# Output stage and routing of a Mamba block with routed experts: two stages in turn, or one pipeline over blocks

## The chip, the cores and the metric

The kernel runs on one core of one Trainium2 chip. The metric is the device time of one execution in microseconds (us). A core has five queues of instructions: PE (TensorE, matmuls), ACT (ScalarE), DVE (VectorE), POOL (GpSimd) and SP (SyncE, which here issues every DMA). Each works through its own list in order and waits on semaphores for the others.

## What is computed

A layer over 16 sequences of 256 tokens with 256 features (4096 tokens). The part that the change touches is this, cut from the reference:

```python
Y = Y * jax.nn.silu(gate)                       # 512 channels, gate = layernorm(x) @ W_gate.T
x = x + Y @ W_out.T                             # output projection and residual
x2 = _layernorm(x)
gate_logits = jnp.einsum('bsd,ed->bse', x2, gate_w)          # 8 experts
topw, sel = jax.lax.top_k(gate_logits, 2)
topw = jax.nn.softmax(topw, axis=1)             # over the 256 tokens of a sequence
```

Ahead of it come a layernorm, a projection, a convolution and a state-space mixer over 32 heads, which give Y. Behind it come the experts (an MLP shared by all, with a low-rank part for each expert), weighted by topw and added to x.

## The kernel before, in words

The program is a row of stages: load and moments, values, decay, mixer, output stage (`stage_mixer_out`, L819), routing (`stage_route`, L976), experts (`stage_experts`, L1240). A stage begins when all engines have ended the one ahead. Tokens are cut into 8 blocks of 512 (`NBLK`, `BLK`), a block into 4 tiles of 128. Every matmul is done in three passes (`three_passes`, L71): each operand is held as a rounded high part and a low part (names in `_h` and `_l`), so ScalarE copies to the high part and VectorE subtracts for the low part.

**Output stage**, by slots n: TensorE computes the gate of block n (4 channel tiles `ct`, 6 matmuls each, into 4 PSUM banks `ps_g`), then the output projection of block n-1 (48 matmuls into `ps_o`). ScalarE takes the Silu of each gate tile (`sg`, L924), POOL multiplies Y by it in `yb` (L944), ScalarE copies to `u_h` (L929), VectorE subtracts to `u_l` (L957). The projection of a block waits for all four `u_l` of it (L901). VectorE adds x (L964) and takes the moments (`bn_stats`, L970). x lies in SBUF for all 32 tiles and is also stored to x1 in HBM. At the end the moments of all tiles become mean and rstd (L88 to L100).

**Routing**, by slots n: VectorE normalises block n+1 (L1140), TensorE turns it by 8 transposes into `ps_t` (two sets of banks, L1069), ScalarE copies to `x2h` (L1117), VectorE subtracts to `x2l` (L1152), both go to HBM; TensorE computes the logits of block n-1 (6 matmuls, L1079) and, after ScalarE's copy to `lgT` (L1122), turns those of block n-2 (L1086). The experts' weights are loaded in the same stage and split on ScalarE and POOL (class `Weights`, L811 and L816) into tiles that lie over `xh` and `xl`, the inputs of the gate, which nobody reads any more. After the last block, VectorE takes the two highest logits of all 32 tiles (L1165 to L1187), and the softmax follows (L1192 to L1198).

The order is written out by hand in each engine's function: `slots` calls `slot(n, k)` for two blocks, then in a hardware loop, then for the last. What is fixed by it is the order on each queue; when something starts is set by its waits.

## Time and profile before

| | us |
|---|---|
| median of 3 runs | 2055.07 (2054.79 to 2062.38) |
| the profiled execution, its own time | 2063.75 |
| its span, first to last instruction | 2062.0 |
| TensorE busy in the span | 1905.9 (92%) |
| VectorE, POOL, ScalarE busy | 1521.6, 1228.2, 1083.5 |
| granted TensorE clock, mean over the span | 0.962 |

All times below are counted from the span's start. A timeline row gives the start, the duration, the engine, the line, the operation, what it writes and reads, how many such instructions in a row, and in brackets how long the engine had been idle before it and what ended that. TensorE's matmuls overlap, so the spacing of their starts tells more than their durations. The granted clock has two levels: 1.00 is 2.4 GHz and 0.50 is 1.2 GHz.

### The profile page before, as it was taken

The numbers are of one execution on the slowest core, as the hardware profiler recorded it, in microseconds if no ns is written. First come the engines' busy times: TensorE is split into PE (matmuls) and PEld (weight loads), VectorE is DVE, ScalarE is ACT, GpSimd is POOL, SyncE is SP. The second block draws the span as 40 slices with busy tenths as digits, with TensorE's granted clock in tenths as the row PEclk, the third lists the DMA queues.
The fourth block names the chain that finished last, engine by engine and source line by source line (L and its number), as shares of the span: only waits on it lengthen the run. The fifth ranks groups of instructions, "written<-read, shape, count | busy, mean of one in ns | idle before, by whom it ended". The sixth has DMA issues, their size and how long they took to land. (4 is left out here: it accounts for less than half of the span.)

```text
span 2062.0 us, 33808 instructions
## 1 busy us (share of the span) xinstructions
PE 1905.9 (92%) x11718; PEld 1682.1 (82%) x11718; DVE 1521.6 (74%) x2468; ACT 1083.5 (53%) x1881; POOL 1228.2 (60%) x1730
## 2 busy tenths in 40 slices
PE   3773999999999999999999999999896599999997
PEld 3772888888888888888888888888795488888886
DVE  5995778778778778778778778777456387777775
ACT  3664556566566656656556556565433243333332
POOL 2553666666666666666666666665444176666664
PEclk9886999999999999999999999999997799999998
DMA  3335334333334233333343443440656411111210
GB/s 105 122 133 159 94 73 95 87 75 85 85 78 81 86 81 74 89 85 74 88 85 73 90 85 71 71 85 14 166 158 234 126 38 60 58 59 57 60 38 21
DMA packets 138565, 180.34 MB, mean 87 GB/s; under 512 B 43665, under 2 KB 83889, under 8 KB 138417
## 3 DMA queue, kind: packets, MB, share of 16 engines
q1 hardware_dynamic: 138416, 178.44, 35.0%
q8 instruction: 84, 1.38, 0.3%
q14 instruction: 65, 0.52, 0.1%
HBM read 135.64 MB, written 42.76 MB: 87 GB/s over the span
## 5 line engine op out<-in xcount | busy, mean ns | idle before, releaser
L604 POOL TENSOR_SCALAR mix_dec<-mix_cum,c_cumT 128x256 f32<-128x256 f32 (+1 forms) x1024 | 417.3, 428 | 397.3 <-DVE mix_ps_c L770 388.9
L644 PE MATMUL mix_ps_c<-mix_bc 128*128 128x128 f32 (+1 forms) x3072 | 547.9, 271 | 1.5 <-DVE mix_m_l L779 1.1
L762 DVE TENSOR_TENSOR mix_bc<-mix_ps_p,mix_bc 128x512 fp32r<-128x512 f32 x512 | 346.8, 687 | 191.3 <-ACT mix_bc L725 124.0
L644 PEld LDWEIGHTS mix_ps_c<-mix_bc 128*128 128x128 f32 x3072 | 459.6, 190 | 19.0 <-issue 3.2
L732 ACT ACTIVATE mix_m_h<-mix_ps_c 128x384 fp32r<-128x384 f32 x512 | 249.5, 492 | 412.2 <-DVE mix_ps_c L770 411.9
L73 PE MATMUL mix_ps_p<-m_xh,mix_w_h 128*128 128x512 f32 x1024 | 400.7, 391 | 14.6 <-DVE mix_w_l L739 10.7
L74 PE MATMUL mix_ps_p<-m_xl,mix_w_h 128*128 128x512 f32 x1024 | 400.8, 391 | 0.0
L75 PE MATMUL mix_ps_p<-m_xh,mix_w_l 128*128 128x512 f32 x1024 | 400.4, 391 | 0.0
L610 POOL TENSOR_TENSOR mix_dec<-mix_dec,mix_mask 128x512 f32<-128x512 f32 x256 | 332.2, 1298 | 21.3
L770 DVE TENSOR_TENSOR mix_ps_c<-mix_ps_c,mix_dec 128x384 f32<-128x384 f32 x512 | 283.9, 560 | 66.6 <-PE mix_ps_c L644 66.0
L779 DVE TENSOR_TENSOR mix_m_l<-mix_ps_c,mix_m_h 128x384 fp32r<-128x384 f32 x512 | 274.1, 549 | 22.4 <-ACT mix_m_h L732 4.7
L657 PE MATMUL mix_ps_y<-mix_m_h,mix_vp 128*128 128x256 f32 (+1 forms) x1024 | 283.7, 277 | 1.0 <-DVE mix_m_l L779 1.0
L654 PE MATMUL mix_ps_y<-mix_m_l,mix_vp 128*64 128x256 f32 (+1 forms) x1024 | 259.1, 253 | 0.0
L1548 POOL TENSOR_TENSOR ffn_ch_f<-ffn_ch_f,ffn_wbc 128x512 f32<-128x512 f32 (+1 forms) x96 | 160.0, 1670 | 136.9 <-DVE ffn_ch_f L1617 130.3
L73 PEld LDWEIGHTS mix_ps_p<-m_xh,mix_w_h 128*128 128x128 f32 x1024 | 193.2, 189 | 47.1 <-issue 11.3
L75 PEld LDWEIGHTS mix_ps_p<-m_xh,mix_w_l 128*128 128x128 f32 x1024 | 192.8, 188 | 41.2
L74 PEld LDWEIGHTS mix_ps_p<-m_xl,mix_w_h 128*128 128x128 f32 x1024 | 193.0, 188 | 31.3
L723 ACT ACTIVATE mix_dec<-mix_dec 128x768 f32<-128x768 f32 x256 | 214.4, 838 | 5.2 <-POOL mix_dec L610 5.2
L657 PEld LDWEIGHTS mix_ps_y<-mix_m_h,mix_vp 128*128 128x128 f32 x1024 | 192.4, 188 | 11.5 <-DVE mix_m_l L779 1.2
L721 ACT ACTIVATE mix_bc<-mix_ps_p 128x512 fp32r<-128x512 f32 x256 | 153.6, 600 | 82.8 <-PE mix_ps_p L75 79.1
L725 ACT ACTIVATE mix_bc<-mix_ps_p 128x512 fp32r<-128x512 f32 x256 | 153.2, 598 | 0.1
L654 PEld LDWEIGHTS mix_ps_y<-mix_m_l,mix_vp 128*64 128x64 f32 x1024 | 139.9, 137 | 0.0
(239 smaller groups left out, 3251.4 us busy)
## 6 DMA issues: line engine op xcount, KB each, us to landing
mix_cum<-cum_scratch SPq DMA_DIRECT2D x64, 1024.0 KB, 9.2
vT_scratch<-e_vs SPq DMA_DIRECT2D x16, 512.0 KB, 3.0
val_scratch<-e_vtok SPq DMA_DIRECT2D x16, 512.0 KB, 2.7
mix_w_raw<-w_bc SPq DMA_DIRECT2D x32, 256.0 KB, 4.4
mix_vst<-val_scratch SPq DMA_DIRECT2D x128, 64.0 KB, 6.9
mix_vT<-vT_scratch SPq DMA_DIRECT2D x64, 128.0 KB, 2.9
y_scratch<-mix_yst SPq DMA_DIRECT2D x64, 128.0 KB, 2.5
out_yb<-y_scratch SPq DMA_DIRECT2D x64, 128.0 KB, 2.9
```

Of the source, the lines that this page charges most:

```text
L73: pe.matmul(out, wh, xh, start=start, stop=False, skip_group_check=skip)
L74: pe.matmul(out, wh, xl, start=False, stop=False, skip_group_check=skip)
L75: return pe.matmul(out, wl, xh, start=False, stop=stop, skip_group_check=skip)
L604: last = pool.tensor_scalar(dec[t % 3][:, s, c * SEQ:c * SEQ + w], cum[i % 3][:, j, s * SEQ + c * P:(s + 1) * SEQ], ncumT[:, tile, g * GH ...
L610: pool.tensor_tensor(tri, tri, mask[:].unsqueeze(1).unsqueeze(1).broadcast_to([P, 2, 2, P]), ALU.add).then_inc(msk_done, 1)
L644: return pe.matmul(ps_c[:, s, c * SEQ:c * SEQ + SEQ - c * P], bc[t % 2][:, keys, 0, own], bc[t % 2][:, queries, 1, seen], start=c == 1 and ...
L654: return pe.matmul(ps_y[0:GCH, seen], vp[o][:, s * CPS + c, j, 0, :], m_l[t % 2][:, s, mine], start=False, stop=(j == GH - 1 and s == 1 an ...
L657: return pe.matmul(ps_y[:, seen], vp[o][:, s * CPS + c, j, :, :].rearrange("p h q -> p (h q)"), m_h[t % 2][:, s, mine], start=(j == 0 and ...
L732: act.activation(m_h[(t - 1) % 2][:, s, :], ps_c[:, s, 0:LW], ACT.Copy).then_inc(mh_done, 1)
L762: v.tensor_tensor(bc[t % 2][:, 1, b, :], ps_p[(2 * t + b) % PB][:], f32(bc[t % 2][:, 0, b, :]), ALU.subtract).then_inc(bl_done, 1)
L770: v.tensor_tensor(ps_c[:, s, 0:LW], ps_c[:, s, 0:LW], dec[(t - 1) % 3][:, s, :], ALU.mult).then_inc(mt_done, 1)
L779: v.tensor_tensor(m_l[(t - 1) % 2][:, s, :], ps_c[:, s, 0:LW], f32(m_h[(t - 1) % 2][:, s, :]), ALU.subtract).then_inc(ml_done, 1)
```

## The change

`stage_mixer_out` and `stage_route` become one stage, `stage_back`. It walks over steps s = 0 to 10 without a hardware loop. In step s TensorE does the output projection of block s-1, the gate of block s, the logits of block s-3, the turning of those logits, and the turning of block s-2. ScalarE takes the root for block s-2, the four Silus of block s, the copy to `lgT` of block s-3, the four copies to `u_h` of block s, and x2h of block s-2. VectorE does x2l(s-3), the normalising of s-2, residual and moments of s-1 (now per block), and the four `u_l` of s.

PSUM has 8 banks: the gate has now two of them instead of four, `ps_t` one set instead of two; `sg`, `x2h`, `x2l`, `xn` and `lgT` have fewer buffers, and x is held for two blocks. The experts' weights are loaded in step 2, split by ScalarE in steps 7 to 9 and by POOL after its last multiplication. The choice of the two highest logits and the softmax are cut into three parts: blocks 0 to 3 (after step 7's work), 4 and 5 (in step 10), 6 and 7 (at the end).

```diff
@@ stage_mixer_out and stage_route are removed, stage_back is new @@
-def stage_mixer_out(nc, d, keep):
-def stage_route(nc, d, keep, expert_weights):
+def stage_back(nc, d, keep, expert_items):
...
+        out_w = Weights(sc, "wo", [("out", wo_h, wo_l, [((al, al, al), d["w_out"])])])
+        route_w = Weights(sc, "wr", [("route", wr_h, wr_l, [((al, al, slice(0, E)), d["w_route"])])])
+        expert_w = Weights(sc, "we", expert_items)
...
+        sg = [sc.sb(f"sg{k}", [P, BLK]) for k in range(2)]
...
+        xn = sc.sb("xn", [P, TPB, DM])
+        x2h, x2l = (sc.sb(n, [P, KT, BLK], F32R) for n in ("x2h", "x2l"))
...
+        PARTS = ((0, 4), (4, 6), (6, 8))
...
+        ps_g = [sc.bank(f"ps_g{k}") for k in range(2)]
+        ps_o = [sc.bank(f"ps_o{b}") for b in range(2)]
+        ps_t = [sc.bank(f"ps_t{kt}") for kt in range(KT)]
+        ps_l, ps_lt = sc.bank("ps_l"), sc.bank("ps_lt")
...
+        LASTSTEP = NBLK + 3
...
+            def load_x(n):
+                k = n % 2
+                at_least(sp, xn_ready, n - 1)
+                at_least(sp, x1_out[k], 16 * (n // 2))
+                sp.dma_start(x_sb[k][:], x_view[:, n * TPB:(n + 1) * TPB, :]).then_inc(x_in[k], 16)
...
+            load_y(0)
+            out_w.load(sp)
+            load_x(0)
+            sp.dma_start(ident[:], d["ident"]).then_inc(small_in, 16)
+            sp.dma_start(rank[:], d["rank"]).then_inc(small_in, 16)
+            route_w.load(sp)
+            for s in range(LASTSTEP + 1):
+                if live(s + 1):
+                    load_y(s + 1)
+                if s == 0:
+                    load_x(1)
+                if s == 2:
+                    expert_w.load(sp)
+                if live(s - 2):
+                    m = s - 2
+                    sp.wait_ge(x_done, 2 * (m + 1))
+                    sp.dma_start(d["x1"][:, m * TPB:(m + 1) * TPB, :], x_sb[m % 2][:]).then_inc(x1_out[m % 2], 16)
+                    if live(s):
+                        load_x(s)
+                if live(s - 3):
+                    m = s - 3
+                    sp.wait_ge(hi_done, m + 1)
+                    sp.dma_start(d["x2h"][m], f32(x2h[:])).then_inc(x2_out, 16)
+                    sp.wait_ge(lo_done, m + 1)
+                    sp.dma_start(d["x2l"][m], f32(x2l[:])).then_inc(x2_out, 16)
+            for p in range(len(PARTS)):
+                store_part(p)
+            sp.wait_ge(x2_out, 32 * NBLK)
+            for k in range(2):
+                sp.wait_ge(x1_out[k], 16 * (NBLK // 2))
+            sp.wait_ge(out, 16 * (4 + 2 * len(PARTS)))
...
+        @block.tensor
+        def _(pe):
+            def gate(n):
+                cols = slice(n * BLK, (n + 1) * BLK)
+                for ct in range(CT):
+                    at_least(pe, sg_done, CT * n + ct - 1)
+                    for kt in range(KT):
+                        last = three_passes(pe, ps_g[ct % 2][:], wg_h[:, kt, ct * P:(ct + 1) * P],
+                                            wg_l[:, kt, ct * P:(ct + 1) * P], xh[:, kt, cols], xl[:, kt, cols],
+                                            kt == 0, kt == KT - 1)
...
+            def turn_part(p):
+                a, b = PARTS[p]
+                pe.wait_ge(sg_done, CT * NBLK)
+                at_least(pe, soft_exp, p)
+                pe.wait_ge(top_done, 2 * (p + 1))
+                for c in range(CPS):
+                    last = pe.transpose(ps_g[0][0:4 * (b - a), c * P:(c + 1) * P],
+                                        top[p][:, c, :, :].rearrange("p r s -> p (r s)"), ident[:])
+                last.then_inc(topT_done, 1)
+                at_least(pe, hot_copied, p)
+                pe.wait_ge(hot_done, 2 * (p + 1))
+                for g in range(a // 2, b // 2):
+                    last = pe.transpose(ps_g[1][:, (g - a // 2) * P:(g - a // 2 + 1) * P],
+                                        hot[:, g * 8:(g + 1) * 8, :, :].rearrange("p t r e -> p (t r e)"), ident[:])
+                last.then_inc(hotT_done, 1)
+            for s in range(LASTSTEP):
+                if live(s - 1):
+                    project_out(s - 1)
+                if live(s):
+                    gate(s)
+                if live(s - 3):
+                    logits(s - 3)
+                if s == NBLK:
+                    turn_part(0)
+                if live(s - 3):
+                    turn_logits(s - 3)
+                if live(s - 2):
+                    turn(s - 2)
+            turn_part(1)
+            turn_part(2)
+        @block.scalar
+        def _(act):
+            out_w.split_hi(act)
+            route_w.split_hi(act)
+            def soften(p):
+                a, b = PARTS[p]
+                act.wait_ge(mx_done, p + 1)
+                act.activation(soft[p][:], ps_g[0][0:4 * (b - a), 0:SEQ], ACT.Exp, bias=mx[p][:, 0:1],
+                               accum_out=tot[p][:, 0:1]).then_inc(soft_exp, 1)
+                act.wait_ge(hotT_done, p + 1)
+                act.activation(hotT[:, a // 2:b // 2, :].rearrange("p b l -> p (b l)"), ps_g[1][:, 0:(b - a) // 2 * P],
+                               ACT.Copy).then_inc(hot_copied, 1)
+            for s in range(LASTSTEP):
+                if live(s - 2):
+                    act.wait_ge(var_ready, s - 1)
+                    act.activation(rstd[s % 2][:], rstd[s % 2][:], ACT.Sqrt).then_inc(root_done, 1)
+                if live(s):
+                    for ct in range(CT):
+                        act.wait_ge(g_done, CT * s + ct + 1)
+                        at_least(act, u_done, CT * s + ct - 1)
+                        act.activation(sg[ct % 2][:], ps_g[ct % 2][:], ACT.Silu).then_inc(sg_done, 1)
+                if live(s - 3):
+                    act.wait_ge(l_done, s - 2)
+                    at_least(act, lt_done, s - 3)
+                    act.activation(lgT[:], ps_l[:], ACT.Copy).then_inc(lT_done, 1)
+                if live(s):
+                    at_least(act, o_done, 2 * (s - 1))
+                    for ct in range(CT):
+                        act.wait_ge(u_done, CT * s + ct + 1)
+                        act.activation(u_h[s % 2][:, ct, :], yb[s % 2][:, ct, :], ACT.Copy).then_inc(uh_done, 1)
+                if live(s - 2):
+                    m = s - 2
+                    act.wait_ge(tr_done, m + 1)
+                    at_least(act, l_done, m)
+                    at_least(act, x2_out, 32 * m)
+                    for kt in range(KT):
+                        last = act.activation(x2h[:, kt, :], ps_t[kt][:], ACT.Copy)
+                    last.then_inc(hi_done, 1)
+                if s == NBLK - 1:
+                    expert_w.split_hi(act, 0, 4)
+                if s == NBLK:
+                    soften(0)
+                    expert_w.split_hi(act, 4, 6)
+                if s == NBLK + 1:
+                    expert_w.split_hi(act, 6, None)
+            soften(1)
+            soften(2)
+        @block.gpsimd
+        def _(pool):
+            out_w.zero(pool)
+            route_w.zero(pool)
+            expert_w.zero(pool)
+            for s in range(NBLK):
+                k = s % 2
+                pool.wait_ge(y_in[k], 128 * (s // 2 + 1))
+                for ct in range(CT):
+                    pool.wait_ge(sg_done, CT * s + ct + 1)
+                    pool.tensor_tensor(yb[k][:, ct, :], yb[k][:, ct, :], sg[ct % 2][:], ALU.mult
+                                       ).then_inc(u_done, 1)
+            expert_w.split_lo(pool)
...
+            def normalise(m):
+                k = m % 2
+                v.wait_ge(root_done, m + 1)
+                v.reciprocal(rstd[k][:], rstd[k][:]).then_inc(rstd_done, 1)
+                v.wait_ge(rstd_done, m + 1)
+                at_least(v, tr_done, m)
+                for q in range(TPB):
+                    last = v.tensor_scalar(xn[:, q, :], x_sb[k][:, q, :], mean[k][:, q:q + 1], rstd[k][:, q:q + 1],
+                                           ALU.subtract, ALU.mult)
+                last.then_inc(xn_ready, 1)
...
+            def route(p):
+                a, b = PARTS[p]
+                on = slice(a * TPB, b * TPB)
+                wide = [P, (b - a) * TPB, E]
+                done = 9 * p
+                v.wait_ge(lg_done, b)
...
+            v.wait_ge(small_in, 32)
+            for s in range(LASTSTEP):
+                if live(s - 3):
+                    v.wait_ge(hi_done, s - 2)
+                    for kt in range(KT):
+                        last = v.tensor_tensor(x2l[:, kt, :], ps_t[kt][:], f32(x2h[:, kt, :]), ALU.subtract)
+                    last.then_inc(lo_done, 1)
+                if live(s - 2):
+                    normalise(s - 2)
+                if live(s - 1):
+                    residual(s - 1)
+                if live(s):
+                    for ct in range(CT):
+                        low(s, ct)
+                if s == NBLK - 1:
+                    route(0)
+                if s == NBLK:
+                    highest(0)
+                if s == NBLK:
+                    share(0)
+                if s == NBLK + 2:
+                    route(1)
+                if live(s - 3):
+                    v.wait_ge(lt_done, s - 2)
+                    v.tensor_copy(lg[:, (s - 3) * TPB:(s - 2) * TPB, :],
+                                  ps_lt[:].rearrange("p (q e) -> p q e", q=TPB)[:, :, 0:E]).then_inc(lg_done, 1)
+            highest(1)
+            share(1)
+            route(2)
+            highest(2)
+            share(2)
...
-            keep["x"] = sc.sb("x1", [P, TILES, DM])
-            stage_mixer_out(nc, d, keep)
             w, items = expert_weights(keep["xh"], keep["xl"], d)
-            stage_route(nc, d, keep, items)
+            stage_back(nc, d, keep, items)
```

On TensorE, in the steady state: before, block 1's gate and then block 0's projection, shown at the first place where both stand. `out_ps_g` is the gate, `out_ps_o` the projection.

```order
L73 MATMUL out_ps_g<-m_xh,k_wg_h 128x512
L74 MATMUL out_ps_g<-m_xl,k_wg_h 128x512
L75 MATMUL out_ps_g<-m_xh,k_wg_l 128x512
L73 MATMUL out_ps_o<-out_wo_h,out_u_h 128x256
L74 MATMUL out_ps_o<-out_wo_l,out_u_h 128x256
L75 MATMUL out_ps_o<-out_wo_h,out_u_l 128x256
```

In the change, the end of block 5's gate up to the first matmul of its projection, with what each waits for. `bk_ps_l` are logits, `bk_ps_lt` the turned logits, `bk_ps_t` the turned x2.

```order
L75 MATMUL bk_ps_g<-m_xh,k_wg_l 128x512
L73 MATMUL bk_ps_l<-bk_x2h,bk_wr_h 128x512 [waits bk_lT_done,bk_lo_done]
L74 MATMUL bk_ps_l<-bk_x2l,bk_wr_h 128x512
L75 MATMUL bk_ps_l<-bk_x2h,bk_wr_l 128x512
L73 MATMUL bk_ps_l<-bk_x2h,bk_wr_h 128x512
L74 MATMUL bk_ps_l<-bk_x2l,bk_wr_h 128x512
L75 MATMUL bk_ps_l<-bk_x2h,bk_wr_l 128x512
L993 MATMUL bk_ps_lt<-bk_ident,bk_lgT 128x128 [waits bk_lg_done,bk_lT_done]
L993 MATMUL bk_ps_lt<-bk_ident,bk_lgT 128x128 x3
L976 MATMUL bk_ps_t<-bk_ident,bk_xn 128x128 [waits bk_lo_done,bk_xn_ready]
L976 MATMUL bk_ps_t<-bk_ident,bk_xn 128x128 x7
L73 MATMUL bk_ps_o<-bk_wo_h,bk_u_h 128x256 [waits bk_x_done,bk_ul_done]
```

Before, what follows a block's gate is the projection of the block ahead of it, and the next gate follows that; now between a block's gate and its own projection, which waits for `bk_ul_done`, stand six logit matmuls and twelve transposes.

On ScalarE: before, two blocks of the output stage.

```order
L924 ACT_TABLE_LOAD
L924 ACTIVATE out_sg<-out_ps_g 128x512 x4
L929 ACTIVATE out_u_h<-out_yb 128x512 x4
L924 ACTIVATE out_sg<-out_ps_g 128x512 x4
L929 ACTIVATE out_u_h<-out_yb 128x512 x4
```

In the change, one step of the pipeline and the beginning of the next.

```order
L1046 ACT_TABLE_LOAD
L1046 ACTIVATE bk_rstd<-bk_rstd 128x4
L1051 ACT_TABLE_LOAD
L1051 ACTIVATE bk_sg<-bk_ps_g 128x512 x4
L1055 ACTIVATE bk_lgT<-bk_ps_l 128x512
L1060 ACTIVATE bk_u_h<-bk_yb 128x512 x4
L1067 ACTIVATE bk_x2h<-bk_ps_t 128x512 x2
L1046 ACT_TABLE_LOAD
L1046 ACTIVATE bk_rstd<-bk_rstd 128x4
```

The copy to `lgT`, which waits for the logits, now stands between the four Silus and the four copies to `u_h`; a Sqrt stands between one step's Silus and the next, with a table load on either side of it.

## Rows read from the trace of the kernel before

**Rows 1.** Windows: busy us of PE, PEld, DVE, ACT, POOL; granted clock, DMA share, GB/s
```profile
1463.30:1466.70 3.40, 3.40 (x9) 2.64 (x8) 1.26 (x2) 1.26 (x2) 3.38 (x3) 0.50 1.15 201
1489.00:1500.00 11.00, 11.00 (x73) 10.09 (x72) 5.58 (x11) 4.48 (x8) 5.17 (x4) 1.00 0.67 207
1552.00:1620.00 68.00, 33.81 (x150) 27.70 (x150) 37.66 (x81) 23.25 (x39) 25.63 (x20) 0.68 0.57 206
```

**Rows 2.** Timeline of TensorE, first matmul of the output stage and of the experts
```profile
1452.47 0.77 PE L73 MATMUL out_ps_g<-m_xh,k_wg_h 128*128 128x512 f32 x1 [4.45 <-PEq L486]
...
1620.03 0.79 PE L73 MATMUL ffn_ps_a<-ffn_x2h,m_xh 128*128 128x512 f32 x1 [10.95 <-DMA ffn_x2l<-x2l_scratch]
```

**Rows 3.** Timeline of TensorE, a steady block: gate, projection, next gate
```profile
1487.81 0.40 PE L73 MATMUL out_ps_g<-m_xh,k_wg_h 128*128 x1
...
1493.27 0.28 PE L73 MATMUL out_ps_o<-out_wo_h,out_u_h 128*128 128x256 f32 x1
...
1499.03 0.40 PE L73 MATMUL out_ps_g<-m_xh,k_wg_h 128*128 x1
```

**Rows 4.** Timeline of ScalarE, the same block
```profile
1489.39 0.60 ACT L924 ACTIVATE out_sg<-out_ps_g 128x512 f32<-128x512 f32 x1 [4.16 <-PE out_ps_g L75]
...
1493.97 2.19 ACT L929 ACTIVATE out_u_h<-out_yb 128x512 fp32r<-128x512 f32 x4
```

**Rows 5.** Timeline of POOL, the first block and the same steady one
```profile
1463.32 5.91 POOL L944 TENSOR_TENSOR out_yb<-out_yb,out_sg 128x512 f32<-128x512 f32 x4 [9.94 <-DMA out_yb<-y_scratch]
...
1490.07 5.38 POOL L944 TENSOR_TENSOR out_yb<-out_yb,out_sg 128x512 f32<-128x512 f32 x4 [5.50 <-ACT out_sg L924]
```

**Rows 6.** Timeline of VectorE, the first block and the same steady one
```profile
1468.23 2.39 DVE L957 TENSOR_TENSOR out_u_l<-out_yb,out_u_h 128x512 fp32r<-128x512 f32 x2
...
1494.62 3.18 DVE L957 TENSOR_TENSOR out_u_l<-out_yb,out_u_h 128x512 fp32r<-128x512 f32 x4 [4.48 <-ACT out_u_h L929]
```

**Rows 7.** Timeline of TensorE in routing at full clock: turn, logits, turned logits
```profile
1584.21 1.04 PE L1069 MATMUL rt_ps_t<-rt_ident,rt_xn 128*128 128x128 f32 x8
1585.01 0.48 PE L73 MATMUL rt_ps_l<-rt_x2h,rt_wr_h 128*128 128x512 f32 x1
...
1586.49 0.60 PE L1086 MATMUL rt_ps_lt<-rt_ident,rt_lgT 128*128 128x128 f32 x4
```

**Rows 8.** Timeline of TensorE, the two idle times in the first blocks
```profile
1461.81 0.50 PE L73 MATMUL out_ps_g<-m_xh,k_wg_h 128*128 128x512 f32 x1 [1.76 <-ACT out_sg L924]
...
1470.76 0.35 PE L73 MATMUL out_ps_o<-out_wo_h,out_u_h 128*128 128x256 f32 x1 [1.59 <-DVE out_u_l L957]
```

**Rows 9.** Timeline of ScalarE: a table load, and the copy to lgT
```profile
1459.87 1.28 ACT L924 ACT_TABLE_LOAD   x1
...
1586.68 0.60 ACT L1122 ACTIVATE rt_lgT<-rt_ps_l 128x512 f32<-128x512 f32 x1 [0.31 <-PE rt_ps_l L75]
```

**Rows 10.** Timeline of VectorE: moments, normalise, x2l, and the two highest logits
```profile
1551.90 0.21 DVE L88 TENSOR_TENSOR k_mean<-out_st 128x32 f32<-128x32 f32 x1
...
1584.88 1.37 DVE L1140 TENSOR_SCALAR rt_xn<-k_x,k_mean,k_rstd 128x256 f32 x4
1586.41 1.29 DVE L1152 TENSOR_TENSOR rt_x2l<-rt_ps_t,rt_x2h 128x512 fp32r<-128x512 f32 x2 [0.15 <-ACT rt_x2h L1117]
...
1587.71 6.00 DVE L1140 TENSOR_SCALAR rt_xn<-k_x,k_mean,k_rstd 128x256 f32<-128x256 f32 x4
...
1602.75 0.42 DVE L1165 TENSOR_REDUCE rt_best<-rt_lg 128x32 f32<-128x256 f32 x1
...
1607.49 0.42 DVE L1181 TENSOR_TENSOR rt_hot<-rt_cand,rt_best 128x256 f32<-128x256 f32 x1
```

**Rows 11.** Timeline of SP: y loads of two blocks, and the store of the softmax
```profile
1453.80 5.33 SPq L872 DMA_DIRECT2D out_yb<-y_scratch  x8
...
1612.52 0.45 SPq L1053 DMA_DIRECT2D soft_scratch<-rt_soft  x1
```

**Rows 12.** Timeline of POOL, its largest split of a weight
```profile
1593.52 3.50 POOL L816 TENSOR_TENSOR m_xl<-rt_w_wd,m_xh 128x1536 fp32r<-128x1536 f32 x1
```

458 lines of the change are left out of this document (152 added, 306 removed).

## The prediction

> **What bounds the kernel now.** I read the windows first [rows 1]. The change touches one stretch: from TensorE's first gate matmul at 1452.47 us to the experts' first matmul at 1620.03 us [rows 2], 167.6 us. What is ahead (decay, mixer) and behind (experts) has the same instructions before and after. The stretch has two halves. In the output stage TensorE is busy through (11.00 of 11.00 us in a window of the steady state); in routing it is busy 33.81 of 68.00 us, at a mean granted clock of 0.68. So a reader would want to lay the second half under the first, and the change does that.
>
> Then I read the timeline of one steady block, engine by engine. TensorE starts a block's gate at 1487.81, the output projection of the block *before* at 1493.27, and the next gate at 1499.03 [rows 3]: gate 5.46 us (24 matmuls), projection 5.76 us (48 matmuls), 11.2 us a block, no gap. What comes of the gate takes longer: ScalarE's first Silu starts 1.58 us after the gate's start and its four copies to u_h go from 1493.97 (0.55 us each) [rows 4], POOL multiplies from 1490.07 to 1495.45 [rows 5], and VectorE ends the four subtractions to u_l at 1497.80 [rows 6]. **From the gate's start to the last u_l it is 9.99 us.** The projection needs that last u_l. Today TensorE does another block's projection and the next gate in that time, 11.2 us of other work; nobody waits.
>
> **The change, part by part.** The step's order on TensorE is now projection(s-1), gate(s), logits(s-3), turn_logits(s-3), turn(s-2), and then projection(s), which waits for every u_l of block s. Between the gate and the projection that depends on it stand now only the routing pieces: logits 1.48 us, four transposes 0.43 us at their spacing, eight transposes 0.80 us [rows 7]. TensorE's own work in a step is 5.76+5.46+1.48+0.43+0.80 = 13.9 us.
>
> *The step.* The chain that TensorE waits for: projection 5.76, then 9.99 from gate to last u_l, about 0.15 to wake TensorE (VectorE's end at 1470.62, the matmul at 1470.76, [rows 6, 8]) = 15.9 us as the least. In the steps with logits (3 to 7) ScalarE's copy to lgT stands ahead of the four u_h: it waits for the logits' end, so gate 5.46 + logits 1.48 + matmul's tail 0.17 + lgT 0.60 [rows 9] = 7.7, first u_h 0.65, four u_l 2.5, wake 0.15: 11.0, and with the projection 16.8 us. In steps 1 and 2 the seven small moment instructions on VectorE, each some 0.2 us [rows 10], run now under POOL's multiplications and can each wait for one, up to POOL's end; the four u_l follow that, 5.76+2.26+5.4+0.2+2.5+0.15 = 16.3, to 17 if POOL is lengthened. I take 16.9 for all seven steps from projection 0 to projection 7: 118.3 us. Ends: 15.9 (111) and 17.5 (122).
>
> What VectorE does under it (residual, normalise, x2l, moments: 1.3+1.4+1.3+0.3+1.4+1.3 = 7 us) fits in the 13.5 us before the first u_l can start. ScalarE has a second price a step: Sqrt and Silu alternate, so two table loads of 1.28 us each step [rows 9]. Its x2h copies end about 1 us into the step and the first Silu can start at 5.76+1.58 = 7.3 us, so I cost them at nothing; without that cover they would be 2.6 us a step.
>
> *The clock.* TensorE will stand idle 0.65 us for lgT and some 1.9 us for u_l in each step. After an idle of 1.76 us (to 1461.81) the trace shows the granted clock at 0.50, the lower of its two levels, from 1463.3 to 1466.7 [rows 1], so 3.4 us that did the work of 1.7, a loss of 1.7 us; after 1.59 us (to 1470.76) no such stretch follows [rows 8]. So a step loses between 0 and 1.7 us. The gap here is above both, with short transposes in front of it: I take 1.4 us, seven times 9.8 us. Ends 0 and 12.
>
> *The start.* Now the y loads are issued before w_out, which gains a microsecond for POOL; but ScalarE's first Silu stands behind the split of w_route too, whose load stands behind 8 y loads (5.33 us), w_out, x, ident and rank on SP's queue [rows 11]. It is issued near 1460. The y loads landed 4.2 us behind their last issue (1459.13 to POOL's start at 1463.32, [rows 5, 11]); I take 3.5 us, then 0.4 for the split and 1.28 for a table load [rows 9]: Silu at about 1465.2, POOL at 1465.9. From POOL's start to the projection it was 7.4 us [rows 5, 8], so projection 0 starts near 1473 (1470.76 before). With only two gate banks TensorE stands idle meanwhile and starts cold: 1473.5. Ends 1471 and 1475.
>
> *The tail*, from the start of projection 7. Routing's last blocks are still three steps deep, and VectorE carries them in order: route(0) on 16 tiles 3.7 (13 instructions; 5.2 us for 32 tiles, 1602.75 to 1607.9, [rows 10]); x2l 1.3; normalise 1.7; residual and moments 4.0; highest and share with ScalarE's Exp between 1.8; x2l 1.3; normalise(7) behind ScalarE's weight splits and a table load 3; turn, x2h, x2l of block 7: 0.8+1.1+1.3 = 3.2; route(1) 3.3; highest(1), share(1) 1.8; route(2) 3.3; highest(2), share(2) 1.8: 32 us. The experts' weights now are split only after the last gate, since their tiles lie over xh and xl; POOL's nine subtractions, of which the largest is 3.5 us [rows 12], run under just this chain. What that does to VectorE is in [rows 10]: four normalise instructions took 1.37 us alone and 6.00 us beside POOL's splits. There are two such batches: I add 4 each, and 2 for the cold clock: 42 us. Then 8 us from the last share to the experts' first matmul (7.5 from the soft store's issue to it, [rows 2, 11], plus issue). Tail 50 us; ends 41 and 56.
>
> A rule of the Trainium skill stands beside these rows (SBUF — State Buffer, "Who interferes with whom"): VectorE and GpSimd share one port pair as an exclusive lock, taken by VectorE instructions with two SBUF inputs or in a two-port mode, and the other "fully blocks" for the whole instruction. The 6.00 against 1.37 us agree with that. By the rule a tail's VectorE instruction waits for at most one POOL instruction, up to 3.5 us for the largest split; were there no such lock, the sum would be 8 us lower.
>
> **The sum.** 1473.5 + 118.3 + 9.8 + 50 = 1651.6 us for the experts' first matmul, against 1620.03: **+31.6 us**. The profiled execution took 2063.75 us (span 2062.0 us), so 2095.4 in its terms. The median of the runs is 2055.07, 8.7 us lower; the difference carried over gives **2087 us**. About 0.5% (10 us) is what a measurement of this kernel can tell from no change.
>
> **Rivals.**
> - *TensorE stays the bound* (the other side). The step would be TensorE's own 13.9 us: 1473.5 + 7×13.9 + 41 = 1612, which is 8 us faster, 2047 us. It decides where the chain from the gate's start to the last u_l is under 8.2 us. For it: [rows 1], TensorE busy through, routing half empty. Against it: the chain measures 9.99 us with nothing else in its way [rows 3, 6]. A rule of the Trainium skill points this way (Perfetto Trace Analysis, "Optimization Strategy"): where the most contended engine changes over time, interleaving the regimes may help. The two halves in [rows 1] are such regimes; no run here shows it yet. Chance 0.04.
> - *The chain holds, but the clock stays full and the tail is short.* 1472 + 7×16.3 + 43 = 1629: +9 to +15 us, 2064 to 2070. For it: the idle of 1.59 us without a fall. Against: gaps here are longer. Chance 0.14.
> - *SP's queue stalls the pipeline.* Step 2 puts the experts' 15 loads (at 5.33/8 = 0.67 us each, [rows 11], 10 us of issue) into the queue ahead of the x1 store, which load_x waits to land; x2h/x2l stores stand behind, and ScalarE's x2h of the next block waits for those to land with a single buffer, the Sqrt and Silu behind it. SP needs some 11 us of a 17 us step (8 y loads 5.3, four issues 2, the landing of the x1 store 3), so the backlog of 10 us is gone within two steps, or costs some 6 us once: +38 us, 2093. Chance 0.2.
> - *The forecast*: chain unhidden, the clock falling in most steps. Chance 0.62.
>
> **How the numbers follow.** All cases but the first are slower; in the second the edge of 10 us is reached in half. So slower 0.89, same 0.08, faster 0.03. For the range: all low ends together +11 (1471+111+0+41 = 1623 would be +3, but they don't fall together), all high ends some +45 and with SP's stall +51. I give 2068 to 2103.
>
> **What would show it.** In the changed profile: TensorE's projections some 17 to 18.5 us apart and each released by VectorE's u_l; ScalarE's u_h released not by POOL but ready behind lgT; granted clock under 0.9 in the pipeline; some 42 us between the start of projection 7 and the last share, with VectorE's small instructions stretched beside POOL's splits. Steps of 14 us with TensorE never waiting would prove me wrong, and so would a tail under 35 us.

## The result and the profile after

The changed kernel takes **2090.4 us** (median of 4 runs, 2084.4 to 2092.9), the kernel before beside it 2055.6 (2054.8 to 2062.4): ratio 1.0158, 95% interval 1.0127 to 1.0188. The forecast was 2087 (2068 to 2103). The profiled execution took 2090.03 us with a span of 2088.2. The two profiles lie 26.3 us apart (2063.75 and 2090.03), the medians 34.8: the profiled execution before was 8.7 us slower than its median, the one after 0.4 us faster than its own. So the rows of before, taken as they stand, make the change look cheaper than it is.

From the first gate matmul (1454.05) to the experts' first matmul (1649.48) it is now 195.4 us, 27.9 more than the 167.6 of [rows 2]. Windows of core 0 (busy us of PE, PEld, DVE, ACT, POOL; granted clock; DMA share; GB/s): the start up to projection 0, its first 3.4 us, one steady step, and the tail from projection 7.

```profile
1454.05:1478.63 24.58, 10.10 (x24) 7.16 (x25) 4.73 (x6) 7.11 (x11) 12.76 (x15) 0.64 0.56 153
1478.63:1482.00 3.37, 3.37 (x16) 3.37 (x17) 0.00 (x0) 0.00 (x0) 0.00 (x0) 0.50 0.41 125
1565.76:1582.33 16.57, 14.36 (x91) 12.53 (x91) 12.03 (x26) 9.35 (x16) 5.18 (x4) 1.00 0.66 223
1598.89:1649.48 50.59, 19.77 (x104) 14.60 (x105) 33.21 (x84) 18.74 (x31) 17.52 (x9) 0.77 0.30 105
```

TensorE was busy through in the output stage [rows 1] and is now idle 2.2 us of the 16.57 in a steady step. The timeline of TensorE, a selection of the rows that had to wait, shows where: 0.69 us for the copy to lgT ahead of the turned logits, 1.52 us for VectorE's last u_l ahead of the projection. No gate matmul waits in steps 5 to 7, so the smaller number of gate banks does not hold them. Projections 0 to 2, with no routing pieces behind their gates or only the turned x2, wait 3.5 to 4.5 us.

```profile
1478.63 0.55 PE L73 MATMUL bk_ps_o<-bk_wo_h,bk_u_h 128*128 128x256 f32 x1 [4.48 <-DVE bk_u_l L1101]
1496.46 0.39 PE L73 MATMUL bk_ps_o<-bk_wo_h,bk_u_h 128*128 128x256 f32 x1 [4.39 <-DVE bk_u_l L1101]
1513.82 0.47 PE L73 MATMUL bk_ps_o<-bk_wo_h,bk_u_h 128*128 128x256 f32 x1 [3.52 <-DVE bk_u_l L1101]
...
1562.71 0.66 PE L993 MATMUL bk_ps_lt<-bk_ident,bk_lgT 128*128 128x128 f32 x4 [0.69 <-ACT bk_lgT L1055]
1565.76 0.39 PE L73 MATMUL bk_ps_o<-bk_wo_h,bk_u_h 128*128 128x256 f32 x1 [1.52 <-DVE bk_u_l L1101]
...
1649.48 0.80 PE L73 MATMUL ffn_ps_a<-ffn_x2h,m_xh 128*128 128x512 f32 x1 [9.40 <-DMA ffn_x2l<-x2l_scratch]
```

The timeline of ScalarE, one steady step, answers to [rows 4]. The fourth Silu ends at 1577.81, lgT waits 0.81 us for the logits, the four u_h stand behind it; x2h then waits 0.35 us for a store, and only after that come the two table loads. The last row is VectorE's, in the same step: the four u_l start as soon as the first u_h is there and end at 1582.28, and the projection starts at 1582.33.

```profile
1577.21 0.60 ACT L1051 ACTIVATE bk_sg<-bk_ps_g 128x512 f32<-128x512 f32 x1 [0.76 <-PE bk_ps_g L75]
1578.63 0.60 ACT L1055 ACTIVATE bk_lgT<-bk_ps_l 128x512 f32<-128x512 f32 x1 [0.81 <-PE bk_ps_l L75]
1579.12 2.18 ACT L1060 ACTIVATE bk_u_h<-bk_yb 128x512 fp32r<-128x512 f32 x4
1581.65 1.09 ACT L1067 ACTIVATE bk_x2h<-bk_ps_t 128x512 fp32r<-128x512 f32 x2 [0.35 <-DMA x2l_scratch<-bk_x2l]
1582.75 1.28 ACT L1046 ACT_TABLE_LOAD   x1
```

```profile
1579.78 2.50 DVE L1101 TENSOR_TENSOR bk_u_l<-bk_yb,bk_u_h 128x512 fp32r<-128x512 f32 x4 [1.91 <-ACT bk_u_h L1060]
```

The start, timeline of ScalarE: the first Silu stands behind the split of the routing weights, which waits 2.25 us for them.

```profile
1463.82 1.06 ACT L811 ACTIVATE bk_wo_h<-bk_wo_out 128x1024 fp32r<-128x1024 f32 x1 [14.93 <-DMA bk_wo_out<-w_out]
1467.13 0.42 ACT L811 ACTIVATE bk_wr_h<-bk_wr_route 128x256 fp32r<-128x256 f32 x1 [2.25 <-DMA bk_wr_route<-w_route]
1467.56 1.28 ACT L1051 ACT_TABLE_LOAD   x1
1468.85 1.09 ACT L1051 ACTIVATE bk_sg<-bk_ps_g 128x512 f32<-128x512 f32 x2
```

The tail, timeline of VectorE. After the last u_l it works off route(0), and x2l(5), for which TensorE idles 5.14 us, comes behind that. Three short operations take 3.59, 2.43 and 3.33 us, and normalise 2.29 instead of 1.38.

```profile
1600.97 3.59 DVE L1165 SCALAR_TENSOR_TENSOR bk_lg<-bk_hot,bk_lg 128x128 f32<-128x128 f32 x1
1604.60 0.29 DVE L1147 TENSOR_REDUCE bk_best<-bk_lg 128x16 f32<-128x128 f32 x1
1604.92 2.43 DVE L1149 COPY bk_top<-bk_best 128x16 f32<-128x16 f32 x1
...
1608.64 1.28 DVE L1188 TENSOR_TENSOR bk_x2l<-bk_ps_t,bk_x2h 128x512 fp32r<-128x512 f32 x2
...
1621.61 2.29 DVE L1111 TENSOR_SCALAR bk_xn<-bk_x,bk_mean,bk_rstd 128x256 f32<-128x256 f32 x4
...
1629.13 3.33 DVE L1154 TENSOR_TENSOR bk_cand<-bk_cand,bk_rank 128x64 f32<-128x64 f32 x1
...
1640.92 0.34 DVE L1181 TENSOR_SCALAR bk_soft<-bk_soft,bk_inv 8x256 f32<-8x256 f32 x1
```

POOL's timeline beside it, the two largest of its splits in this stretch:

```profile
1600.91 3.51 POOL L816 TENSOR_TENSOR m_xl<-bk_we_wu,m_xh 128x1536 fp32r<-128x1536 f32 x1
1604.36 2.95 POOL L816 TENSOR_TENSOR m_xl<-bk_we_wg,m_xh 128x1280 fp32r<-128x1280 f32 x1
```

VectorE's 3.59 us end when POOL's 3.51 end, and its 2.43 when POOL's 2.95 end. I read them as waits for POOL; e6 below tests that.

### The profile page after: what moved, and what is told of

Its sections match the earlier page's. It is cut to its first block and busy times, and to the rows that moved or that the text cites. A ratio compares the mean times of both kernels' runs of the same rounds, so it can differ in the third digit from the quotient of the medians.

```text
span 2088.2 us, 33506 instructions
## 1 busy us (share of the span) xinstructions
PE 1909.9 (91%) x11722; PEld 1681.9 (81%) x11722; DVE 1550.2 (74%) x2559; ACT 1103.5 (53%) x1908; POOL 1225.6 (59%) x1729
## 5 line engine op out<-in xcount | busy, mean ns | idle before, releaser
L779 DVE TENSOR_TENSOR mix_m_l<-mix_ps_c,mix_m_h 128x384 fp32r<-128x384 f32 x512 | 274.1, 549 | 22.5 <-ACT mix_m_h L732 4.7
```

What stands on the lines that cost most here:

```text
L779: v.tensor_tensor(m_l[(t - 1) % 2][:, s, :], ps_c[:, s, 0:LW], f32(m_h[(t - 1) % 2][:, s, :]), ALU.subtract).then_inc(ml_done, 1)
```

## The experiments

All edits are made to the changed kernel. The table reads each profile by the same four points: first gate matmul, start of projection 0, start of projection 7, the experts' first matmul. Ratios are to the kernel before on the same chip. Three things must be kept in mind. The intervals of e1 to e7 and e12 overlap that of the change, so what a single one of these edits is worth is read from the profiles and not from the medians. There is one profile for each kernel, and they scatter: five kernels with the same start (the change, e2, e4, e5, e6) need 23.0 to 26.2 us to projection 0, and the change, e3 and e5, whose tails have the same instructions in the same order, 50.6 to 52.1 us. And where the gate comes first (e1, e7 to e12), gate 1 is done ahead of projection 0, so that the third column holds one gate (5.5 us) less.

| kernel | to proj. 0 | proj. 0 to 7 | proj. 7 to experts | stretch | median us | ratio (95%) |
|---|---|---|---|---|---|---|
| before | 18.3 | | | 167.6 | 2055 to 2058 | 1 |
| the change | 24.6 | 120.3 | 50.6 | 195.4 | 2090.4 | 1.0158 (1.0127, 1.0188) |
| e1 gate first | 25.0 | 126.8 | 52.6 | 204.4 | 2095.9 | 1.0183 (1.0165, 1.0201) |
| e2 lgT out of the chain | 23.2 | 117.8 | 51.5 | 192.5 | 2086.3 | 1.0142 (1.0125, 1.0159) |
| e3 routing split late | 22.0 | 120.4 | 52.0 | 194.4 | 2085.6 | 1.0134 (1.0117, 1.0151) |
| e4 route(0) early | 26.2 | 120.0 | 44.8 | 191.0 | 2084.4 | 1.0138 (1.0120, 1.0155) |
| e5 loads spread | 24.6 | 125.8 | 52.1 | 202.5 | 2093.1 | 1.0165 (1.0132, 1.0199) |
| e6 splits last | 23.0 | 119.8 | 54.9 | 197.8 | 2090.9 | 1.0164 (1.0142, 1.0186) |
| e7 e1 and e5 | 25.1 | 124.4 | 51.7 | 201.2 | 2097.2 | 1.0198 (1.0178, 1.0219) |
| e8 order turned round | 23.9 | 94.2 | 52.5 | 170.6 | 2064.5 | 1.0035 (1.0020, 1.0049) |
| e9 e8, tail reordered | 24.3 | 96.5 | 52.6 | 173.3 | 2063.6 | 1.0032 (1.0021, 1.0043) |
| e10 e9, splits in the steps | 24.2 | 103.2 | 38.0 | 165.3 | 2059.8 | 1.0016 (1.0003, 1.0028) |
| e11 e10, splits on VectorE | 23.2 | 96.6 | 39.3 | 159.1 | 2051.1 | 0.9972 (0.9961, 0.9983) |
| e12 e7, lgT late | 27.1 | 126.9 | 50.3 | 204.3 | 2094.2 | 1.0194 (1.0176, 1.0212) |

**e1: the gate ahead of the projection.** My theory: the chain stands bare because a block's projection follows its own gate.

```diff
-                if live(s - 1):
-                    project_out(s - 1)
                 if live(s):
                     gate(s)
+                if live(s - 1):
+                    project_out(s - 1)
```

> TensorE issues gate(s) ahead of project_out(s-1); nothing else is moved. Theory (the chain from a gate's tiles over Silu, multiply, u_h and u_l stands bare because the projection of the same block follows that gate): the chain then runs beside projection s-1, logits and the next gate, the projections stand 14 to 15 us apart (TensorE busy 14.36 a step in the changed kernel, plus the 0.69 us before the turned logits) instead of 16.6 to 18.1, for six of the seven steps; the last projection still waits about 10 to 12 us behind the last gate, and the tail behind it grows by some 5 us because residual(6) and x2l(5) are later against it. In all 14 to 22 us faster than the changed kernel's 2090.4: 2068 to 2076, taking 2072. Rival (VectorE, ScalarE or the half clock hold the step, not the order on TensorE): projections still 16.5 us or more apart and 2086 to 2091.

It came out at 2095.9 us: a miss, and no faster (the stretch is 9.0 us longer in the profile; the intervals of the two ratios overlap). The first two steps are 13.96 and 14.20 us, just as the theory has it; then one of 32.0, then 19.1, 18.5 and 17.7. The timeline of ScalarE shows both causes. The first row is the long one: x2h(1) waits 12.2 us for x2l(0)'s store, which SP issued only at 1520.87, with the gate's third tile waiting for the Silus behind it. The others are one late step:

```profile
1527.35 1.08 ACT L1067 ACTIVATE bk_x2h<-bk_ps_t 128x512 fp32r<-128x512 f32 x2 [12.20 <-DMA x2l_scratch<-bk_x2l]
...
1563.62 0.60 ACT L1055 ACTIVATE bk_lgT<-bk_ps_l 128x512 f32<-128x512 f32 x1 [6.49 <-PE bk_ps_l L75]
1564.12 2.18 ACT L1060 ACTIVATE bk_u_h<-bk_yb 128x512 fp32r<-128x512 f32 x4
1566.20 1.07 ACT L1067 ACTIVATE bk_x2h<-bk_ps_t 128x512 fp32r<-128x512 f32 x2
1567.29 1.28 ACT L1046 ACT_TABLE_LOAD   x1
1568.58 0.20 ACT L1046 ACTIVATE bk_rstd<-bk_rstd 128x4 f32<-128x4 f32 x1
1568.81 1.28 ACT L1051 ACT_TABLE_LOAD   x1
1570.10 1.09 ACT L1051 ACTIVATE bk_sg<-bk_ps_g 128x512 f32<-128x512 f32 x2
```

Nothing in this row of work is idle: from the logits' end, which now lies behind the projection, ScalarE's queue runs 6.5 us through to the next Silu, and TensorE, two gate banks deep, waits 2.2 us for that. The queue on ScalarE was written for the other order on TensorE. So the order on TensorE was one of two causes that had to go together. The first two steps, which have no logits yet and no x2h that waits for a store, show what it is worth.

**e7: the same with the experts' loads spread over steps 2 to 6**, to tell the two apart.

```diff
-                if s == 2:
-                    expert_w.load(sp)
+                if 2 <= s <= 6:
+                    expert_w.load(sp, *((0, 2), (2, 3), (3, 4), (4, 6), (6, None))[s - 2])
```

> Gate(s) ahead of project_out(s-1), as in the run before with that order alone, and the loads of the experts' weights spread over steps 2 to 6. That run had projections 13.96 and 14.20 us apart first, then one step of 32.0 with 14.5 us of idle, then 19.1, 18.5 and 17.7. Theory (two causes: the long idle is ScalarE's x2h(1) waiting 12.2 us for the store of x2l(0), issued late and landing late because SP and the DMA queues hold the experts' loads; the 18 to 19 us steps are ScalarE's own order, where the copy to lgT waits for logits that now stand behind the projection, with u_h, x2h, two table loads and the next Silus behind it): the step of 32 falls to 18 to 21 us, the others stay at 17.5 to 19, total 2080 to 2086. Rival (the long idle comes from SP's y loads and x stores themselves): a step of 28 us or more remains, 2092 to 2097.

2097.2 us, a miss: the step of 32.0 became 25.6, neither the theory's 18 to 21 nor the rival's 28 or more, and another of 23.5 appeared. x2h(1) still waits 6.22 us for the store of x2l(0). On SP that store stands behind load_x, which waits until the x1 store has landed (issued 1508.85, load_x at 1515.59), and needs 6.4 us itself from its issue at 1516.56 to x2h at 1522.99. The loads' being together was half of the stall. The other half I put down to the order on SP with one x2h buffer; no run changes either, so that is not shown. The undisturbed steps (17.3 us) agree with the ScalarE cause.

**e12: e7 with lgT behind u_h, and the turned x2 ahead of the turned logits.**

```diff
-                if live(s - 3):
-                    turn_logits(s - 3)
                 if live(s - 2):
                     turn(s - 2)
+                if live(s - 3):
+                    turn_logits(s - 3)
```

(and on ScalarE the loop over u_h and the copy to lgT behind it change places.)

> Gate(s) ahead of project_out(s-1) with the experts' loads spread, as in the run that had late steps of 17.3 us, and with the copy to lgT behind the four copies to u_h on ScalarE and the turned x2 ahead of the turned logits on TensorE; x2h and the Sqrt stay where they are. Theory (ScalarE's queue is the bound of the gate-first order because links that wait for TensorE's work behind the projection stand ahead of the next Silus; taking lgT out of it leaves x2h, which waits for the turn behind projection and logits, then two table loads and Sqrt): steps of 15.5 to 16.4 us, still above the 14.6 us reached when x2h too is moved behind the next Silus. Rival (u_h behind lgT is no link, VectorE's residual is): 17.3 us as before. The whole kernel 2080 to 2092.

The one late step that nothing else disturbs is 15.6 us instead of 17.3: lgT was a link, and x2h with the two table loads is the one left. The whole, 2094.2 us, missed the 2080 to 2092: steps of 24.9, 24.2 and 18.7 us remain, in which x2h waits 7.45, 6.50 and 1.62 us for the x2l store.

**e2: in the change's own order, lgT out of the chain** (the edit of e12, without the gate's move).

> ScalarE's copy to lgT stands behind the four copies to u_h, and the turned logits behind the turned x2 on TensorE; the projection keeps its place ahead of the gate. Theory (the copy to lgT, 0.60 us and a wait for the logits, is a link of the chain): u_h no longer waits for it, the last u_l comes 1 to 1.5 us earlier after the gate, the idle before the projection goes or becomes one of 0.3 us before the turned logits, and the step falls from 16.6 to about 15.5 us: some 5 to 8 us in all, 2083 to 2086. Rival (POOL's four multiplies, 5.3 us, end last in the chain anyway, or the wait only moves to the turned logits): steps of 16.4 us or more, 2088 to 2091.

The step falls from 16.56 to 15.86 us in the last three steps, the idle ahead of the projection from 1.52 to 0.51 us, while that ahead of the turned logits grows from 0.69 to 0.97 (TensorE's timeline of this kernel):

```profile
1574.27 0.66 PE L993 MATMUL bk_ps_lt<-bk_ident,bk_lgT 128*128 128x128 f32 x4 [0.97 <-ACT bk_lgT L1060]
1575.43 0.39 PE L73 MATMUL bk_ps_o<-bk_wo_h,bk_u_h 128*128 128x256 f32 x1 [0.51 <-DVE bk_u_l L1101]
```

From projection 0 to 7 it is 2.4 us less, under the 5 to 8 expected: the first four steps hardly gained, and the rest of the 3.0 us by which the stretch is shorter is the scatter of the start and the tail. The median, 2086.3, misses the 2083 to 2086 by a little. lgT is a link of the chain, as the prediction put it, worth 0.7 us a step.

**e3: the start.**

```diff
             out_w.split_hi(act)
-            route_w.split_hi(act)
...
+                if s == 0:
+                    route_w.split_hi(act)
```

(behind u_h of block 0; on VectorE the same.)

> The two splits of the routing weights, on ScalarE and on VectorE, stand behind block 0's copies to u_h and u_l instead of ahead of its first Silu. Theory (the first Silu waits 2.25 us for the routing weights, whose load is the last that SP issues, and 0.42 us for their split): the first Silu comes at 14.8 minus 2.7 = 12.1 us after the first gate matmul, projection 0 at 24.6 minus 2.7 = 21.9 us, and the kernel is 2 to 3 us faster, 2087 to 2088. Rival (POOL's multiply waits for the y load anyway): projection 0 still 24 us or more after the first gate matmul, no difference.

Projection 0 starts at 22.0 instead of 24.6 us, and the first Silu no longer waits for the routing weights: that wait was on the path. Its size is less certain than the 2.6 us suggest, since w_route lands at different times: ScalarE waits 1.60 us for it in e2, 2.25 in the change and 3.29 in e4, and they reach projection 0 after 23.2, 24.6 and 26.2 us. Of the 2.6 us the stretch kept 1.1, since the tail was 1.4 us longer in this profile. The median is 2085.6, under the 2087 to 2088 expected.

**e4: route(0) ahead of residual(6)** in step 7 instead of behind the last u_l.

```diff
                 if live(s - 2):
                     normalise(s - 2)
+                if s == NBLK - 1:
+                    route(0)
                 if live(s - 1):
                     residual(s - 1)
...
-                if s == NBLK - 1:
-                    route(0)
```

> VectorE finds the two highest logits of the first four blocks (route(0)) in step 7 ahead of residual(6), where it idles 1.83 and 1.92 us, instead of behind the last u_l, where it took 9.7 us (4.5 without the two stretches of 3.59 and 2.43 us beside POOL's splits of the experts' weights) and held back x2l(5). Theory (the tail's first 10 us are route(0) in VectorE's queue): projection 7 comes 0.5 to 2 us later, x2l(5) 7 to 9 us earlier, and the tail from projection 7 to the experts' first matmul is 42 to 45 us instead of 50.6: 2082 to 2086 in all. Rival (the tail is held by the path residual, moments, Sqrt, turn and logits of block 7, which needs neither): tail of 49 to 51 us, 2090 to 2092.

The tail is 44.8 us instead of 50.6, within what the theory gave, and 2084.4 in all. The steps ahead paid nothing (120.0 against 120.3). A large part of the lengthening beside POOL only moved: the four normalise of block 6 now take 4.41 us.

**e5: the loads spread, in the change's own order.**

> The 15 loads of the experts' weights are issued in pieces over steps 2 to 6 (two, three or a few at a time) instead of all in step 2; the order on TensorE is that of the change. Theory (in the changed kernel SP's 15 loads are hidden, step 4 lost only 0.7 us to them): steps 3 and 4, now 18.1 and 17.3 us, come down by no more than 1 us together, and the time is the changed kernel's within its spread, 2087 to 2091. Rival (the 3 MB behind the x2 stores and y loads are what makes steps 3 and 4 longer than the 16.6 us of the later ones): both 16.6 us, 2 us faster or more.

Steps 3 and 4 are 18.1 and 16.6 us instead of 18.1 and 17.3, so SP's 15 loads had cost the change 0.7 us in step 4 at most, as the theory said; with the loads where they were, e3 and e4 have 16.57 and 16.64 us there. But the whole is 2093.1, above the 2087 to 2091 expected: step 7 is 22.9 us, since with seven loads issued at 1566.68 to 1570.97, in step 6, x2h waits for the store behind them, as ScalarE's timeline shows. In the change the loads stand in step 2, where no x2 store is under way yet.

```profile
1585.45 1.09 ACT L1067 ACTIVATE bk_x2h<-bk_ps_t 128x512 fp32r<-128x512 f32 x2 [8.79 <-DMA x2l_scratch<-bk_x2l]
```

**e6: POOL's splits behind the last share.**

```diff
+            pool.wait_ge(soft_done, len(PARTS))
             expert_w.split_lo(pool)
```

> POOL waits for the last share before it splits the experts' weights, so none of its subtractions runs beside VectorE's routing; the experts' stage pays for it, since the splits (17.5 us of POOL) then stand ahead of its weights. Theory (the tail is stretched by VectorE's short operations waiting for POOL: 3.59, 2.43, 2.29, 1.20 and 3.33 us where the same forms take 0.23, 0.17, 1.38, 0.17 and 0.23 us elsewhere, together 10.7 us, nearly all in VectorE's queue on the tail's path): from the start of projection 7 to the last share 32 to 35 us instead of the changed kernel's 42.4, no 128-partition operation of route above 0.8 us. Rival (the stretches lie beside waits for TensorE and ScalarE and cost little): 40 us or more. The whole kernel: about 2090 less 8 and plus up to 17, so 2088 to 2100.

From projection 7 (1595.09) to the last share's end (1626.80) it is 31.7 us; in the change 42.4 (1598.89 to 1641.26). Nothing up to the last share needs the splits' results, and the edit moves nothing else, so what VectorE and POOL cost each other there is **10.7 us**, give or take the 1.5 us by which like tails differ. The operation that took 3.59 us, in VectorE's timeline of this kernel:

```profile
1596.64 0.29 DVE L1166 SCALAR_TENSOR_TENSOR bk_lg<-bk_hot,bk_lg 128x128 f32<-128x128 f32 x1
...
1626.46 0.34 DVE L1182 TENSOR_SCALAR bk_soft<-bk_soft,bk_inv 8x256 f32<-8x256 f32 x1
```

The splits then stand ahead of the experts, so the kernel (2090.9 us) gains nothing.

**e8: the order turned round on every engine.** ScalarE gets lgT(s-4) and x2h(s-3) behind the Silus, so that from Sqrt to Silu nothing waits for this step's projection. The loads are spread as in e5, the routing weights are split late as in e3, and VectorE's order is new too. TensorE's part, its old and new order:

```diff
             for s in range(LASTSTEP):
+                if live(s):
+                    gate(s)
                 if live(s - 1):
                     project_out(s - 1)
-                if live(s):
-                    gate(s)
+                if live(s - 4):
+                    turn_logits(s - 4)
+                if live(s - 2):
+                    turn(s - 2)
                 if live(s - 3):
                     logits(s - 3)
...
-                if live(s - 3):
-                    turn_logits(s - 3)
-                if live(s - 2):
-                    turn(s - 2)
```

> A pipeline with the order turned round on every engine: TensorE gate(s), project_out(s-1), turn_logits(s-4), turn(s-2), logits(s-3); ScalarE Sqrt(s-2), Silu(s), lgT(s-4), x2h(s-3), u_h(s), so that nothing between a Sqrt and the Silus behind it waits for the step's own projection; VectorE normalise, x2l, u_l, residual, and route(0) in the wait for projection 7; the experts' loads spread, the routing weights' split late. It is one step longer at the end. Theory (once the chain gate to u_l has a whole projection and ScalarE's queue has no link through the projection, TensorE's own work is the bound): steps of 14.2 to 15 us in the middle, projection 0 at 22 to 23 us, projection 7 at 121 to 125 us behind the first gate matmul instead of 144.8, tail 45 to 51 us: 2060 to 2072, taking 2066. Rival (a further cycle through VectorE, residual, moments, Sqrt, table load and Silu, holds it): steps of 16 us or more, 2076 or more.

2064.5 us against the 2066 expected. The steps are 14.0 to 14.6 us instead of 16.6 to 18.1 (the last, with no gate left to do, 8.4). Several orders changed at once here, so this run shows that they are enough together and not what each is worth. Windows of this kernel: a middle step, in which TensorE is busy 14.18 of 14.60 us, and the tail.

```profile
1530.63:1545.23 14.60, 14.18 (x92) 12.55 (x91) 8.74 (x25) 8.59 (x14) 5.03 (x5) 1.00 0.88 255
...
1568.21:1620.67 52.46, 23.32 (x109) 17.83 (x107) 31.86 (x96) 13.76 (x28) 15.39 (x7) 0.61 0.34 126
```

**e9: e8 with the tail reordered**: two parts instead of three, route(0) behind normalise(7), softmax 0 behind x2h(7), and the last Sqrt and normalise behind x2h and x2l. The edit, in part and against e8:

```diff
-        PARTS = ((0, 4), (4, 6), (6, 8))
+        PARTS = ((0, 4), (4, 8))
...
-                if s == NBLK:
-                    route(0)
                 if live(s - 1):
                     residual(s - 1)
+                if s == NBLK + 1:
+                    route(0)
```

> The turned-round pipeline of the run before (2064.5 us; projection 7 at 118.2 us behind the first gate matmul, then 52.5 us to the experts' first matmul), with only the tail's order changed: routing in two parts, blocks 0 to 3 and 4 to 7, instead of three; VectorE's route(0) behind normalise(7) instead of ahead of residual(7); the softmax of part 0 behind x2h(7) on ScalarE instead of ahead of it; x2h and x2l ahead of the next Sqrt and normalise once there are no gates. Theory (in that tail block 7's own chain was kept waiting in the queues: 6.1 us of route(0) ahead of residual(7) on VectorE, x2h(7) 8 us behind the softmax on ScalarE, and a third part of 4.6 us after the second): projection 7 to the experts' first matmul 35 to 42 us instead of 52.5, the kernel 10 to 17 us faster, 2048 to 2056: at or below the 2057 us of the kernel before. Rival (POOL's splits of the experts' weights, 17.5 us, hold VectorE up wherever its short operations stand, or the splits end last themselves): 47 us or more, 2059 to 2065.

The rival held: tail 52.6 us, the kernel 2063.6. With route(0) out of the way, block 7's own normalise ran beside the splits (VectorE's timeline):

```profile
1588.18 5.89 DVE L1113 TENSOR_SCALAR bk_xn<-bk_x,bk_mean,bk_rstd 128x256 f32<-128x256 f32 x4
```

**e10: e9 with the splits moved into the steps**, each when the columns of xh and xl that it overwrites have been read. The edit, in part and against e9:

```diff
+                if s >= 3:
+                    expert_w.split_lo(pool, *((0, 2), (2, 4), (4, 5), (5, 6), (6, 8))[s - 3])
-            expert_w.split_lo(pool)
+            expert_w.split_lo(pool, 8, 9)
```

(and loads in steps 1 to 5, ScalarE's halves at the end of steps 2 to 7.)

> The kernel of the run before (2063.6 us; steps of 14.0 to 14.6 us, 52.6 us from projection 7 to the experts' first matmul) with one thing moved: the splits of the experts' weights are taken out of the tail. Each weight is loaded in steps 1 to 5, split on ScalarE at the end of steps 2 to 7 and on POOL behind the multiplies of steps 3 to 7, in an order in which the columns of xh and xl that it overwrites have been read by then; only one of nine (1.8 us of POOL) is left for the tail. Theory (what holds the tail is VectorE waiting for POOL: in that run 1.53 and 2.98 us for two 128x4 moments, 4.05 and 5.89 us for normalise instead of 0.16, 0.16, 1.38 and 1.38, on block 7's path): tail 36 to 43 us; the middle steps stay at 14 to 15.5 us, since POOL works 5.2 us of 14.6 and its splits fall beside x2l, u_l and the residual's additions; in all 2048 to 2056. Rival (POOL's splits now stretch VectorE's moments in the middle steps, or the loads delay the x2 stores for which ScalarE waits): middle steps of 16 us or more, 2058 to 2070.

The tail came out as the theory had it (38.0 us) and the middle steps as the rival had them (16.7), though it is u_l that waits, not the moments. The profile's stretch (165.3 us) is shorter than the 167.6 of before, and yet the kernel is no faster (1.0003 to 1.0028): the profiled execution of before was 8.7 us longer than its median. VectorE's and POOL's timelines in step 7: four u_l take 6.20 us instead of 2.50 beside the splits, while x2l, which reads one of its inputs from PSUM, keeps its 1.29.

```profile
1570.80 1.29 DVE L1189 TENSOR_TENSOR bk_x2l<-bk_ps_t,bk_x2h 128x512 fp32r<-128x512 f32 x2 [5.51 <-ACT bk_x2h L1060]
1572.01 6.20 DVE L1100 TENSOR_TENSOR bk_u_l<-bk_yb,bk_u_h 128x512 fp32r<-128x512 f32 x4
```

```profile
1570.70 2.97 POOL L816 TENSOR_TENSOR m_xl<-bk_we_wg,m_xh 128x1280 fp32r<-128x1280 f32 x1
1573.63 1.18 POOL L816 TENSOR_TENSOR m_xl<-bk_we_db,m_xh 128x256 fp32r<-128x256 f32 x1
1574.77 2.29 POOL L816 TENSOR_TENSOR m_xl<-bk_we_bu,m_xh 128x768 fp32r<-128x768 f32 x1
```

**e11: the low halves on VectorE**, in the 5.5 us in which it waits for x2h (against e10; POOL's calls go).

```diff
+                if 3 <= s <= 8:
+                    expert_w.split_lo(v, *((0, 2), (2, 4), (4, 5), (5, 6), (6, 8), (8, 9))[s - 3])
```

> The kernel of the run before (2059.8 us; middle steps of 16.7 us from step 4 on, tail 38.0 us) with the low halves of the experts' weights computed on VectorE, behind normalise in steps 3 to 8 where it idled 5.5 us for x2h, instead of on POOL behind the multiplies. Theory (the 16.7 us steps come from VectorE's u_l waiting for POOL's splits, 4.60 and 6.20 us for four where 2.50 is usual, and with it residual, moments, Sqrt and the next Silus; VectorE needs about 9 us for all the splits by its own rate of 1.22 us for 128x1024): u_l back to 2.5 us, middle steps 14 to 15.3 us, tail 37 to 40 us, the whole stretch 155 to 161 us against the 167.6 of the kernel before: 2050 to 2056. Rival (the splits on VectorE now hold POOL's multiplies back, or VectorE becomes the bound): middle steps of 16 us or more, 2057 or more.

**2051.1 us, ratio 0.9972 (0.9961 to 0.9983)**, within the 2050 to 2056 expected: the only kernel here that is faster than the one before, by 0.3% or 6 us. The interval excludes 1, but the gain is small. Middle steps are 15.3 to 15.4 us, a shade over the range given, as POOL's four multiplies now take 6.2 us instead of 5.0 beside VectorE's splits, and ScalarE's third Silu waits 2.2 us for them. Windows: a middle step, and the tail.

```profile
1547.47:1562.82 15.35, 14.17 (x92) 12.53 (x91) 10.48 (x27) 10.00 (x17) 6.15 (x5) 1.00 0.72 213
1571.21:1610.49 39.28, 20.05 (x107) 15.70 (x105) 22.03 (x79) 9.83 (x20) 0.00 (x0) 0.70 0.42 150
```

## Why the prediction was right, and where it was not

The direction, the cause and nearly the size held: 2090.4 against 2087. The closeness of the size is partly luck: it adds up a stretch that is 3.7 us too long, changes outside the stretch of -1.7 us that were not foreseen, and the 8.7 us between the profiled execution before and its median, which did not recur after. By its steps:

- **The step, 7 times 16.9 (118.3 us).** Cause shown: each projection is released by VectorE's u_l, lgT stands ahead of u_h (e2 takes it out and gains 0.7 us in a steady step), and with another block's projection beside the chain (e1's first steps, e8) the step is 14.0. Size: steady steps are 16.56, near the 16.8 worked out, but under the 17 to 18.5 named as the sign to look for. Steps 1 and 2 without the half clock are 15.8 us (17.83 less 2.03, 17.36 less 1.53), about the 15.9 given as the least, not 16.3 or more: the moments did stretch beside POOL (1.15, 1.29 and 1.13 us), but the first u_h ended later still. In all 120.3 less 5.1 for the clock is 115.2: 3 us too high.
- **The clock, 9.8 us.** Mis-sized: only projections 0, 1 and 2 began at half clock; they took 7.81, 7.31 and 7.30 us instead of 5.78, together 5.1 us. From projection 3 to projection 7, where TensorE idles 0.69 and then 1.52 us in each step, the granted clock is 1.00, and over the whole pipeline it is 0.95, not under 0.9. The reason given, a gap above 1.76 us, was not met by those gaps, which are shorter; the prediction had counted them as 0.65 and 1.9.
- **The start, 21.0 us.** Mis-sized and outside its bounds (18.5 to 22.5): 24.6 us. w_route was issued 7.5 us behind the first gate matmul, as counted, but landed 5.6 us later, not 3.5: 2.1 of the 3.6 us. Most of the rest lies between POOL's start (1469.60) and the projection, 9.0 us instead of the 7.4 and 0.5 counted: with two gate banks TensorE did the third gate tile only then, at half clock, and ScalarE waited 2.53 us for it. The landing varies from run to run, as e3 shows.
- **The tail, 50 us.** 50.6 measured, and here luck helps. What VectorE and POOL cost each other is 10.7 us (e6), not 8, and the rest of the way to the last share 31.7, not 34. The parts listed in the prediction add up to 30.2 us, not to the 32 that it went on with; with the right sum its tail would have been 48.2 us and its forecast 2085. The order in VectorE's queue counts beside the length of its work: e4 takes 5.8 us off by moving route(0). Beside POOL's splits four u_l, with two SBUF inputs, took 6.20 us against 2.50, and x2l, with one input in PSUM, 1.29 both times (e10). A rule of the Trainium skill (SBUF — State Buffer, "Who interferes with whom") says the same: a VectorE instruction with two SBUF inputs contends with a GpSimd instruction that reads SBUF, and the port pair that they share is an exclusive lock. The trace agrees.
- **The sum.** 195.4 us instead of 199.1: the clock and step terms were 7.8 us too high, the start 3.6 and the tail 0.6 too low. Around the stretch two things were not foreseen, together -1.7 us: the mixer ended 1.6 us later, and the experts' stage is 3.3 us shorter (438.7 against 442.0), where its first wait for am_l is 0.68 instead of 2.93 us. The stretch starts between 1447 and 1454 in these profiles and the experts' stage takes 437.9 to 441.0 us in the changed kernels, so both may be scatter.

The rivals. **TensorE stays the bound**: false for the change, which idles 2.2 us a step, as the chain's 9.99 us against 8.2 said. Yet its step of 13.9 us is nearly what e8 has (14.0 to 14.6), and e11 has a tail of 39.3 against its 41 with steps of 14.0 to 15.4, once every engine's order fits. The rule of the Trainium skill for it (Perfetto Trace Analysis, "Optimization Strategy") says that interleaving regimes, between which the most contended engine changes, may help. It is borne out by e11 alone, with 6 us of 2057, after the queues and the splits had been put right. **Full clock and short tail**: half of it, a clock loss of 5.1 us but no short tail. **SP's stall**: at most 0.7 us in the change (e5), but its mechanism is real; with the gate first or the loads in step 6, x2h waits 12.2 and 8.8 us for the x2l store, and the step is 32.0 and 22.9 us.

What stays open: what lets the clock fall in one place and not in another; no run varied an idle time alone. Nor is it shown why the x2l store takes so long to land: 6.0 us in the median in the change against 2.8 before, and 6.1 to 6.6 us for the stores issued from 1543.49 to 1575.50, more than 30 us after the last of the experts' loads (1511.34), so these loads are not the whole cause.

## What to carry to other kernels

Before laying one stage under another, measure the chain from a producer to its consumer on the same engine (9.99 us here) and count what other work stands between the two in the new order; less work than chain leaves the difference bare in every step. Changing the order on one engine then moves the wait into the in-order queues of the others (e1: ScalarE, SP), so write down for each queue which of its waits reaches through the long operation, and move all of them together, and place the work with which VectorE and POOL lengthen each other (u_l from 2.50 to 6.20 us in e10) where the other idles. With TensorE already busy in its half, the whole of this was worth 0.3% here: look first at what the interleaving can give at most.

## What the runs showed of the hardware that was not expected

- A table load of 1.28 us is followed by its ACTIVATE 0.01 us later (in the start the load at 1467.56 ends at 1468.84, and the first Silu starts at 1468.85), and where the input is late the load is done ahead of the wait: in the steady step Silu's load is over some 4 us before its Silu. So it costs only where ScalarE's queue is on the path, as in e1 and in the start.
- The granted clock does not follow from the idle time alone. e7 and e12 run the same instructions on TensorE up to block 0's projection and beyond, and idle 2.5 us ahead of the second half of gate 2 in both; in e7 that step is at 1.00 and takes 13.98 us, in e12 it is at 0.89 and takes 15.51. The kernel before fell to 0.50 after 1.76 us [rows 1, 8]; after the change's 0.69 and 1.52 us in a step the clock stayed up in all five steps, after e1's 0.69 and 2.2 us it fell in two of three. A window of each, e7 and then e12, from projection 0 to 1, and e1's after its idle of 2.21 us:

```profile
1477.06:1491.04 13.98, 11.48 (x73) 10.10 (x72) 8.62 (x21) 7.25 (x11) 5.79 (x6) 1.00 0.31 93
```

```profile
1474.42:1489.93 15.51, 13.02 (x74) 11.27 (x73) 9.18 (x22) 7.24 (x11) 6.33 (x6) 0.89 0.39 105
```

```profile
1570.75:1576.00 5.25, 5.25 (x19) 4.40 (x20) 0.00 (x0) 1.63 (x3) 4.06 (x4) 0.67 0.76 243
```
